# A state-space layer with an FFN: the first FFN layer one step earlier, norms by bn_aggr, other channels per replica

### What does this kernel compute?

```python
def reference(x, ...):
    x = x + attn(_layernorm(x))
    x = x + ffn(_layernorm(x))
    return x

def attn(x):                       # 16 states per channel
    xp = jnp.pad(x, ((0, 0), (1, 1), (0, 0)))
    u = silu(xp[:, :-2] * conv_w[0] + xp[:, 1:-1] * conv_w[1] + xp[:, 2:] * conv_w[2])
    B, C = jnp.split(u @ W_bc + b_bc, 2, axis=-1)
    dt = softplus((u @ W_dt + b_dt) @ W_dtp + b_dtp)
    # h[t] = exp(-exp(A_log) * dt[t]) * h[t-1] + dt[t] * x[t] * B[t];  y[t] = sum over states of C[t] * h[t]
    return ssm_scan(x, -exp(A_log), B, C, dt) + x * Dcoeff

def ffn(x):                        # 128 -> 512 -> 128
    h = layer_norm(x, ln1_g, ln1_b)
    h = gelu(h @ ternary_quant(w1).T + b1)
    h = layer_norm(h, ln2_g, ln2_b)
    return h @ ternary_quant(w2).T + b2
```

### What does the change do?

The first FFN layer of a chunk is done in the step of its second norm (FFN goes from -2 to -1), and its result in the step behind (TAIL from -3 to -2), so that there is one step fewer. The places of the side work are new, and side work keeps to fixed chains in the three side banks. The moments of the two norms come from bn_aggr on VectorE; negating the mean and adding epsilon go to GpSimd, as does the tail's variance. A replica now holds every fourth channel instead of 32 neighbours, with a semaphore for each of the four groups; the residual add on VectorE puts the channels back in order.

```diff
-PE_AT = dict(second=(1, 2, 2, 3), quad2=0, C=2, quad3=3, sums=(4, 5), skip=6, yT=9, zT=8, quad0=7,
-             sumsT=11, conv=(9, 10, 11), first=(11, 11, 12, 13), quad1=14, pre=14, zzT=15, ffn=15)
-ACT_AT = dict(exp_pre=1, ln_pre=1, zzT=0, square0=2, C=3, square1=2, y=4, ffnT=6, sums=7,
-              zT=8, tables=11, pre=15)
-DVE_AT = dict(norm_stats=0, dt_parts=1, residual=8, tail_stats=9, result=15)
-POOL_AT = dict(z=1, zz=5, residual_const=1, rstd_back=4, rstd_tail=5)
+PE_AT = dict(second=(0, 0, 1, 1), quad2=0, sums=(1, 2), quad3=3, sumsT=4, ffn=4, yT=4, C=6, skip=6, quad0=7,
+             zT=9, conv=(10, 10, 11), zzT=10, first=(11, 12, 12, 13), quad1=14, pre=14)
+ACT_AT = dict(exp_pre=1, ln_pre=1, ffnT=2, sums=3, y=4, C=7, zT=9, zzT=10, tables=12, square0=13, square1=14,
+              pre=15)
+DVE_AT = dict(norm_stats=0, dt_parts=1, tail_stats=4, residual=5, result=8)
+POOL_AT = dict(z=1, variance=1, rstd_tail=2, rstd_back=2, zz=3)
...
-        FRONT, COEF, SCAN, BACK, FFN, TAIL = 2, 1, 0, -1, -2, -3
+        FRONT, COEF, SCAN, BACK, FFN, TAIL = 2, 1, 0, -1, -1, -2
...
-                        rows = drive_in[REP * g:REP * g + REP].rearrange("p a t -> p (a t)")
+                        rows = drive_in[g:P:GROUPS].rearrange("p a t -> p (a t)")
                         sp.dma_start(rep[:, qh, g].rearrange("p a t -> p (a t)"),
                                      rows.unsqueeze(1).broadcast_to([REP, GROUPS, 2 * CHUNK])
-                                     ).then_inc(s_rep[qh], 16)
+                                     ).then_inc(s_rep[qh][g], 16)
...
                 def norm_rstd():
-                    wait(pool, s_fstat, h_n.times(4, 4))
-                    wait(pool, s_z, h_n.times(1, 0))
-                    g.tensor_tensor(rstd_f[:, :], mom_f[:, 6], minus_half[:, :], ALU.pow).then_inc(s_frstd, 1)
+                    wait(pool, s_fstat, h_n.times(2, 2))
+                    g.tensor_tensor(minus_mean_f[:, :], mom_f[:, :, 0], minus_one[:, :], ALU.mult)
+                    g.tensor_scalar(var_f[:, :], mom_f[:, :, 1], 1.0, EPS, ALU.mult, ALU.add).then_inc(s_fvar, 1)
+                    wait(pool, s_fvar, h_n.times(1, 1))
+                    g.tensor_tensor(rstd_f[:, :], var_f[:, :], minus_half[:, :], ALU.pow).then_inc(s_frstd, 1)
...
+                def tail_variance():
+                    wait(pool, s_tstat, h_t.times(1, 1))
+                    g.tensor_tensor(var_t[:, 0], mom_t[:, 0], mom_t[:, 0], ALU.mult).then_inc(s_tvar, 1)
+                    wait(pool, s_tvar, h_t.times(3, 1))
+                    g.tensor_tensor(var_t[:, 1], mom_t[:, 1], var_t[:, 0], ALU.subtract).then_inc(s_tvar, 1)
...
                 def rstd_tail():
-                    wait(pool, s_tstat, h_t.times(4, 4))
+                    g.tensor_scalar(var_t[:, 2], var_t[:, 1], 0.0, EPS, ALU.max, ALU.add).then_inc(s_tvar, 1)
                     wait(pool, s_res, h_t.times(1, 0))
-                    g.tensor_tensor(rstd_t[:, :], mom_t[:, 4], minus_half[:, :], ALU.pow).then_inc(s_trstd, 1)
+                    wait(pool, s_tvar, h_t.times(3, 3))
+                    g.tensor_tensor(rstd_t[:, :], var_t[:, 2], minus_half[:, :], ALU.pow).then_inc(s_trstd, 1)
...
-                    if k == 0:
-                        wait(act, s_rep[m.base % 2], m.halves(16 * GROUPS, 16 * GROUPS))
+                    if k < GROUPS:
+                        wait(act, s_rep[m.base % 2][k], m.halves(16, 16))
...
-                def moments(n, stats, m, done, normed, h, scale, plus):
...
-                    if n == 0:
-                        v.tensor_tensor(m[:, 0], stats[:, :, 1], stats[:, :, 4], ALU.add)
-                        v.tensor_tensor(m[:, 1], stats[:, :, 1], stats[:, :, 4], ALU.subtract)
-                        v.tensor_tensor(m[:, 2], stats[:, :, 2], stats[:, :, 5], ALU.add).then_inc(done, 1)
-                    elif n == 1:
-                        v.tensor_scalar(m[:, 4], m[:, 0], -0.5, None, ALU.mult)
-                        v.scalar_tensor_tensor(m[:, 3], m[:, 1], 0.25, m[:, 1], ALU.mult, ALU.mult)
-                        v.tensor_scalar(m[:, 5], m[:, 2], scale / P, plus, ALU.mult, ALU.add).then_inc(done, 1)
-                    else:
-                        v.scalar_tensor_tensor(m[:, 6], m[:, 3], scale, m[:, 5],
-                                               ALU.mult, ALU.add).then_inc(done, 1)
...
+                def front_moments():
+                    for n in range(TT):
+                        last = v.bn_aggr(mom_f[:, n], stats_f[:, n])
+                    last.then_inc(s_fstat, 1)
...
-                    v.tensor_tensor(x2[:, qb], xb[:, :, :],
-                                    side[2][:, :].rearrange("p (n d) -> p n d", n=TT),
+                    by_channel = lambda t: t.rearrange("p n (c g) -> p n c g", g=GROUPS)
+                    v.tensor_tensor(by_channel(x2[:, qb]), by_channel(xb[:, :, :]),
+                                    side[2][:, :].rearrange("p (n g c) -> p n c g", n=TT, g=GROUPS),
                                     ALU.add).then_inc(s_x2, 1)
...
-                def tail_stats(n):
+                def tail_stats():
+
+                    groups = side[0][:, :].rearrange("p (n c w r) -> p w n c r",
+                                                     n=TT, c=HC, w=2)[:, :, :, :, 0]
+                    wait(dve, s_sumst, h_t.times(1, 1))
+                    wait(dve, s_res, h_t.times(1, 0))
+                    v.reduce_sum(mom_t[:, :], groups, AX.X).then_inc(s_tstat, 1)
```

More of the change, by code:

```diff
@@ L71 @@
 DVE_START = dict(DVE_AT, dt_parts=2)
[L72 to L75, removed]
+PE_END = dict(PE_AT, quad3=2, sums=(2, 2), yT=3)
+ACT_END = dict(ACT_AT, ffnT=1, y=2)
+DVE_END = dict(DVE_AT, residual=3)
+POOL_END = dict(POOL_AT, rstd_back=0, zz=1, variance=2, rstd_tail=3)
 RINT = 1.5 * 2.0 ** 23
@@ L410, in norm_z, with back_ready @@
                     for n in range(TT):
-                        last = g.tensor_scalar(z[:, n], xf[:, h_n.base % 2, n], rstd_f[:, n:n + 1],
-                                               shift_f[:, n:n + 1], ALU.mult, ALU.add)
+                        last = g.tensor_scalar(z[:, n], xf[:, h_n.base % 2, n], minus_mean_f[:, n:n + 1],
+                                               rstd_f[:, n:n + 1], ALU.add, ALU.mult)
                     last.then_inc(s_z, 1)
                 def rstd_back():
-                    wait(pool, s_bstat, h_b.times(4, 4))
-                    wait(pool, s_zz, h_b.times(1, 0))
-                    g.tensor_tensor(rstd_b[:, :], mom_b[:, 6], minus_half[:, :], ALU.pow).then_inc(s_brstd, 1)
+                    wait(pool, s_bstat, h_b.times(2, 2))
+                    g.tensor_tensor(minus_mean_b[:, :], mom_b[:, :, 0], minus_one[:, :], ALU.mult)
+                    g.tensor_scalar(var_b[:, :], mom_b[:, :, 1], 1.0 + EPS, EPS * EPS, ALU.mult,
+                                    ALU.add).then_inc(s_bvar, 1)
+                    wait(pool, s_bvar, h_b.times(1, 1))
+                    g.tensor_tensor(rstd_b[:, :], var_b[:, :], minus_half[:, :], ALU.pow).then_inc(s_brstd, 1)
+                def back_ready():
                     wait(pool, s_brstd, h_b.times(1, 1))
-                    g.tensor_tensor(shift_b[:, :], mom_b[:, 4], rstd_b[:, :], ALU.mult).then_inc(s_bshift, 1)
-                def back_ready():
-                    wait(pool, s_bshift, h_b.times(1, 1))
                     wait(pool, s_zztps, h_b.times(1, 0))
@@ L427, in back_zz, with tail_ready @@
                     for n in range(TT):
-                        last = g.tensor_scalar(zz[:, n], x2[:, h_b.base % 2, n], rstd_b[:, n:n + 1],
-                                               shift_b[:, n:n + 1], ALU.mult, ALU.add)
+                        last = g.tensor_scalar(zz[:, n], x2[:, h_b.base % 2, n], minus_mean_b[:, n:n + 1],
+                                               rstd_b[:, n:n + 1], ALU.add, ALU.mult)
                     last.then_inc(s_zz, 1)
+                def tail_variance():
[3 more added lines that the diff above has]
+                    g.tensor_tensor(var_t[:, 1], mom_t[:, 1], var_t[:, 0], ALU.subtract).then_inc(s_tvar, 1)
+                def tail_ready():
+                    wait(pool, s_tvar, h_t.times(3, 2))
                 def rstd_tail():
-                    wait(pool, s_tstat, h_t.times(4, 4))
+                    g.tensor_scalar(var_t[:, 2], var_t[:, 1], 0.0, EPS, ALU.max, ALU.add).then_inc(s_tvar, 1)
                     wait(pool, s_res, h_t.times(1, 0))
-                    g.tensor_tensor(rstd_t[:, :], mom_t[:, 4], minus_half[:, :], ALU.pow).then_inc(s_trstd, 1)
+                    wait(pool, s_tvar, h_t.times(3, 3))
+                    g.tensor_tensor(rstd_t[:, :], var_t[:, 2], minus_half[:, :], ALU.pow).then_inc(s_trstd, 1)
                 def residual_const():
@@ L456, in step @@
                         back_ready()
+                    if pair == at["rstd_tail"] and live(s, TAIL):
+                        tail_ready()
                     if live(s, SCAN):
```

(100 more changed lines are left out.)

91 lines of the change are left out of this document (35 added, 56 removed).

### Where does the old version spend its time?

The page is one execution under the profiler, slowest core; times in us unless marked ns, Lnnn a source line. Parts: engine busy times, 40 slices in busy tenths (PEclk is TensorE's granted clock), DMA queues, the critical chain, the costliest instruction groups (busy, mean ns, idle before and its releaser), DMA issues. The chain is left out here.

```text
span 636.3 us, 7667 instructions
## 1 busy us (share of the span) xinstructions
PE 490.6 (77%) x1760; PEld 167.2 (26%) x1760; DVE 573.0 (90%) x1076; ACT 398.1 (63%) x580; POOL 433.1 (68%) x373
## 2 busy tenths in 40 slices
PE   3917567688889888888778987788787798686795
PEld 2402121222323232332223232222223232222232
DVE  6439999999999999999999999999999999999621
ACT  2554745486766848595767758485857758474253
POOL 4208577777867686887868686878868686776731
PEclk9966987689998978889999889889899988898899
DMA  1357272736345270736355270726354361711001
GB/s 52 71 162 135 99 143 91 134 100 130 104 93 158 35 198 18 158 92 133 118 94 155 45 204 8 173 69 134 115 108 142 60 173 12 179 43 33 16 18 33
DMA packets 37798, 64.24 MB, mean 101 GB/s; under 512 B 2569, under 2 KB 27154, under 8 KB 35730
## 3 DMA queue, kind: packets, MB, share of 16 engines
q1 hardware_dynamic: 37778, 64.02, 43.1%
HBM read 25.73 MB, written 4.72 MB: 48 GB/s over the span
## 5 line engine op out<-in xcount | busy, mean ns | idle before, releaser
L463 POOL TENSOR_TENSOR gated<-state,C_rep 128x1024 f32<-128x1024 f32 x128 | 300.5, 2361 | 61.6 <-DVE state L716 61.2
L716 DVE TENSOR_TENSOR_SCAN state<-decay,driven 128x512 f32<-128x512 f32 x256 | 301.4, 1205 | 0.3 <-issue 0.3
L509 ACT ACTIVATE decay<-rep,neg_a 128x510 f32<-128x510 f32 x256 | 174.7, 713 | 41.6 <-DVE state L716 33.1
L708 DVE TENSOR_TENSOR driven<-B_ps,rep 128x512 f32<-128x512 f32 x256 | 163.4, 684 | 13.1 <-DMA rep<-drive_in 13.1
L876 PE MATMUL B_ps<-u,w_B 128*128 128x512 f32 x128 | 83.6, 741 | 34.8 <-DVE driven L708 34.8
L885 PE MATMUL y_ps<-gated,gather 128*32 128x512 f32 x512 | 78.9, 691 | 34.8 <-POOL gated L463 34.8
L401 POOL TENSOR_TENSOR rstd_f<-mom_f,minus_half 128x4 f32<-128x4 f32 x16 | 16.1, 1009 | 109.0 <-DVE mom_f L735 109.0
L936 PE MATMUL side<-zzT,w1g 128*128 128x512 f32 x128 | 70.1, 657 | 13.2 <-DVE mom_t L783 6.1
L956 PE MATMUL side<-hid,w2c 128*128 128x512 f32 x128 | 64.5, 629 | 0.0
L558 ACT ACTIVATE hid<-side,bias 128x512 f32<-128x512 f32 x64 | 41.4, 686 | 25.8 <-PE side L936 25.7
L916 PE MATMUL side<-zT,diag_conv 128*128 128x512 f32 x96 | 49.7, 638 | 1.4 <-ACT zT L541 1.4
(11 more groups left out here) (123 smaller groups left out, 594.6 us busy)
## 6 DMA issues: line engine op xcount, KB each, us to landing
rep<-drive_in SPq DMA_DIRECT2D x64, 512.0 KB, 8.5
C_rep<-c_dram SPq DMA_DIRECT2D x16, 1024.0 KB, 5.6
xf<-x SPq DMA_DIRECT2D x16, 256.0 KB, 5.6
xb<-x SPq DMA_DIRECT2D x16, 256.0 KB, 5.6
out<-ob SPq DMA_DIRECT2D x16, 256.0 KB, 5.7
consts<-cols SPq DMA_DIRECT2D x1, 512.0 KB
c_dram<-c_rows SPq DMA_DIRECT2D x16, 32.0 KB, 6.5
bias_rows<-bias_parts SPq DMA_DIRECT2D x3, 0.0 KB, 1.7
```

Of the source, the lines that this page charges most:

```text
L463: g.tensor_tensor(gated[:, pair // 2, 2 * (pair % 2):2 * (pair % 2) + 2, :], state[:, pair % 4, :, :], C_rep[:, q, pair // 2, :].unsqueeze ...
L509: a.activation(starts(decay[:, k % DECAYS]), starts(rep[:, m.base % 2, k % GROUPS, 0]), ACT.Exp, scale=neg_a[:, k:k + 1]).then_inc(s_decay, 1)
L708: v.tensor_tensor(driven[drive_bank(k)][:, :], B_ps[n % 2][:, :], rep[:, m.base % 2, k % GROUPS, 1], ALU.mult).then_inc(s_driven, 1)
L716: v.tensor_tensor_scan(state[:, (k // 2) % 4, k % 2], decay[:, k % DECAYS], driven[drive_bank(k)][:, :], 0.0, ALU.mult, ALU.add).then_inc( ...
```

### What were the times without the change?

| | |
|---|---|
| median of 3 runs | 636.75 us (635.61 to 637.09) |
| the profiled execution | 638.09 us, span 636.3 us |
| VectorE busy | 573.0 us (90%) |
| TensorE busy, matmuls | 490.6 us (77%) |
| GpSimd busy | 433.1 us (68%) |
| ScalarE busy | 398.1 us (63%) |
| VectorE scans, 256 | 301.4 us, 1205 ns each |
| VectorE driving terms, 256 | 163.4 us, 684 ns each |
| VectorE first small operation of the tail's variance, 16 | 14.8 us, 923 ns each |
| VectorE waiting for the first replicas | 13.1 us, once |

### What was predicted before the run?

VectorE was taken to bound the steady part at 35.1 us a step. From 636.75 us, 10.5 us (15 steps of 0.7 us) and 11 us at the end came off, giving 615 us, range 600 to 634.

### What happened to the run time?

Slower: a run takes 9.4% more time than it did.

The changed kernel takes 695.86 us (695.58 to 698.12), the kernel before 636.33 us beside it. The ratio is 1.0943, 95% interval 1.0916 to 1.0971: 59.5 us slower, where 615 us had been forecast.

The account below looks back on a forecast made before the run.

Parts of the forecast that it names:

- the loop through the other engines: From one softplus to the next, through GpSimd, TensorE and ScalarE: 34 to 36 us, so only 0.7 of 1.6 us gained.
- VectorE's own work: Steady steps on VectorE: about 1.6 us less per step, from 35.1 us to a floor of 33.5 us.
- Its guess for four bn_aggr: Norm moments on VectorE: four bn_aggr put at 0.3 us, replacing seven small operations of about 0.5 us per norm.
- The end: Behind VectorE's last scan, 38.9 us: one step fewer takes a first layer, second layer and sums off TensorE, 11 us.
- The head: Start of the kernel: starting on the first replica alone gains little, as the first scan precedes an input-load wait.
- The strongest way to slower: Steady steps: a loop of 36.1 us loses 1 us each, strided replicas add to the head; 641 us, slower 0.12.

### Why was the prediction wrong?

The forecast was 615 us, the time is 695.86 us. VectorE's work and what stood in its way were told apart rightly, and one term was far off: the loop through the other engines.

- **VectorE's own work.** The forecast took 1.6 us a step off VectorE. This held, and was a little small: with bn_aggr moments and GpSimd's variance put alone into the kernel before, a step fell by 2.1 us, from 35.39 to 33.26 us, and the kernel to 608.96 us. Its guess for four bn_aggr, 0.3 us, had no row behind it; they took 0.35 us. Nearly half of the saved time came from one operation, the first of the tail's variance, which took 0.92 us on average for 4 elements per partition (14.8 of the 32.4 us by which VectorE's busy time fell).
- **The loop, the step that failed.** The forecast followed one loop through the other engines, from the second norm through transposes, tables, gelus and squares to the next softplus. It added it up to 34 to 36 us, and so counted 10.5 us of gain over the steady steps. By the mean times of the kernel before, the operations that it names come to some 20 us (an estimate); what fills the rest was not written down. The loop measured 40.76 us, from one first table load to the next, and the steady steps cost 68 us. Two things were missing in the sum. First, PSUM banks: the second layer may start only when the softplus input has been read from its bank, and the transposes of z only when the tail result has been read from theirs, behind block 8 on VectorE. In the step shown z was ready at 361.36 us and the result ended at 370.95 us. So the second layer, its sums, statistics and result are part of the loop, and the 2.0 us of squares, which the sum had only on the way to softplus, stand ahead of all of them. Second, the clock: TensorE waited 4.5 and 3.6 us in each step, and behind both waits four matmuls took 3.2 and 3.8 instead of 2.0 us, at a granted clock of 0.57 and 0.50.
- **That this loop is the cause is shown.** With the tail result moved from behind block 8 to behind block 7, nothing else, the kernel took 656.19 us. With the squares moved into the next step, where the kernel before has them, nothing else, 654.10 us. With both, 611.54 us: 39.7, 41.8 and together 84.3 us, so the legs of one loop add. With z sent through another bank, so that it no longer waits for the result (C and the places of both moved along), it took 654.70 us. With the wait that the profile ranks first (VectorE's first scan of a step, for a decay, 61.7 us in all) taken away, the kernel still took 690.42 us.
- **What the move itself costs.** The other parts of the change (bn_aggr, GpSimd's variance, new replicas) in the old order of stages, places and banks take 601.55 us. The new order as handed over costs 94 us against that, and with result and squares moved still 10 us.
- **The end.** The forecast gave 11 us for one step fewer; behind the last scan the span shrank by 5.0 us (38.8 to 33.8 us). From the last residual add to the last result it went from 28.7 to 22.6 us, but that add started 7.3 instead of 6.2 us behind the last scan, with the second layer and the sums of the last chunk but one ahead on TensorE of the transposes that it waits for. Why the step fewer itself gave 6.1 and not 11 us was not separated.
- **The head.** The forecast gave nothing for the replicas. They gave 7.7 us alone (629.14 us), all by faster landing: 4.3 instead of 8.5 us. In the changed kernel the steady steps begin 5.1 us earlier. With the readers waiting for all four groups the time was the same, so the separate semaphores were rightly counted as nothing, and the strided rows wrongly.
- **The strongest way to slower** had been named: a loop of 36.1 us and 641 us. That each step would lengthen by the loop was right; the size was 4.7 us a step too small, and the bank waits and the clock that made it were not in it.

### What carries over to other kernels?

When a stage is moved into the step of its source, write down the whole ring with its PSUM banks and queue orders before counting saved work: who must have read a bank before the next stage may write it is part of the chain, and in-order queues carry such a wait to all that stands behind it. A saved VectorE operation is worth its time only while VectorE has no gaps; once a ring through several engines is longer than its work, only legs of the ring count, and they count for every step. The first wait in the list is where the ring is seen, not where it is closed: taking it away moved the wait to the next operation, while one place number elsewhere gave 40 us.

### What did the hardware show that was not expected?

A VectorE operation on 4 elements per partition took 0.92 us on average before. In one step it started at 342.21 us and ended at 343.33 us. The timeline of GpSimd in the kernel before has beside it:

```profile
340.96 2.35 POOL L463 TENSOR_TENSOR gated<-state,C_rep 128x1024 f32<-128x1024 f32 x1 [1.56 <-DVE state L716]
```

This gating ended at 343.31 us, within 0.02 us of it. So it was in 13 of the 16 steps: the operation started while a gating ran, took 1.04 to 1.12 us and ended within 0.02 us of it. In the other three, behind the last gating, it took 0.16 us:

```profile
619.01 0.16 DVE L785 SCALAR_TENSOR_TENSOR mom_t<-mom_t 128x4 f32<-128x4 f32 x1
```

The Trainium skill ("GPSIMD Engine Reference", "8. Key points") says that GpSimd shares its SBUF interfaces with VectorE and that VectorE instructions with two SBUF inputs contend there. The trace agrees: this operation reads SBUF twice, and lasted as long as the gating where one ran; bn_aggr, with one input, took 0.15 us a piece (0.18 at most) and 0.35 us for four.

Replicas read from every fourth row of a tile landed in 4.3 to 4.6 us, from 32 neighbouring rows in 8.5 us, with equal bytes. The Trainium skill ("SBUF — State Buffer", "Door 1: The DMA port swizzle") says that DMA bandwidth depends on how many of 16 ports the partitions reach; by its map 32 neighbouring rows reach 8 of them, and every fourth of 128 rows reaches all 16 (worked out from its formula). The two landing times, near two to one, agree with that; no run here varied the stride further.
